# Normalised attention rows on ScalarE, z's low half moved, 15 row places, and attention added in three groups

### Which function is being tuned?

```python
x = L0_attn_x                                     # 2 x 1024 x 256
xn = _layernorm(x, axis=-1)
# attention, 16 heads of 16
q = k = elu(xn @ Wqk + bqk)                       # by heads
v = silu(xn @ Wv + bv);  u = silu(xn @ Wu + bu)
kv = einsum('bhnd,bhne->bhde', k, v)
out = einsum('bhnd,bhde->bhne', q, kv)            # back to rows of 256
attn = (u * (_layernorm(out) * ln_g + ln_b)) @ Wo + bo
# experts
probs = softmax(xn @ gate_w.T);  w, idx = top_k(probs, 2);  w = w / w.sum()
ffn = sum over the two experts e of w_e * ((silu(xn @ w1[e].T) * (xn @ w3[e].T)) @ w2[e].T)
return x + attn + ffn
```

### Which lines change?

The normalised rows are computed by ScalarE from a scale and a shift (one more small VectorE operation in `center`), in the iteration after the one in which the pair begins, ahead of that iteration's `silu`; their halves follow there, `n_hi` right behind, and `n_lo` ahead of `h_mul`. `z_lo` stands right behind `h_mul`, ahead of `h_lo`. The gathered rows have 15 places instead of 13; for this, the first five expert outputs lie elsewhere, in places of their own, and the later ones share 12 places (before, all shared 16). The eight pairs are added to the output in groups of three, three and two, ahead of expert adds 15, 21 and 25; before, they were two groups of four, ahead of 17 and 25.

```diff
-RING = 16
+RING = 12
-GX = 13
+GX = 15
...
-FIN_AFTER = {PAIR_AT[4 * i + 3] + 4: (4 * i, 4 * i + 4) for i in range(NP // 4)}
+FIN_AFTER = {PAIR_AT[min(i + 3, NP) - 1] + 4: (i, min(i + 3, NP)) for i in range(0, NP, 3)}
...
+        nshift = view(area, 3612, [2])
...
-        ysb = [view(area, at, [D]) for at in (0, 256, 3616)] + [view(xrow_words, 256 * r, [D]) for r in range(2)]
-        ysb = ysb + [view(regions, E * WCOLS + 256 * r, [D]) for r in range(RING - EARLY_Y)]
-        grow = [xrow_words[:, 512 + 264 * r:512 + 264 * r + D + 2] for r in range(GX)]
+        ysb = [view(area, at, [D]) for at in (0, 256, 3616, 2048, 2304)]
+        ysb = ysb + [view(regions, E * WCOLS + 256 * (r % RING), [D]) for r in range(ST - EARLY_Y)]
+        grow = [xrow_words[:, 264 * r:264 * r + D + 2] for r in range(GX)]
...
-                                     ysb[t % RING], None, compute_op=ALU.add).then_inc(y_added[t % 2], 16)
+                                     ysb[t], None, compute_op=ALU.add).then_inc(y_added[t % 2], 16)
...
-                if t >= RING:
+                if t >= EARLY_Y + RING:
                     act.wait_ge(y_added[t % 2], 16 * (2 + (t - RING) // 2))
...
+            def n_rows(p):
+                act.wait_ge(nshift_ready, p + 1)
+                wait(act, nl_ready, p)
+                for j in range(2):
+                    a.activation(n32[:, j, :], ps_c1[:, j * D:(j + 1) * D], ACT.Identity, bias=nshift[:, j:j + 1],
+                                 scale=rstd2[:, j:j + 1]).then_inc(n_ready, 1)
...
                 if phase(t, 2) is not None:
                     y_norm(phase(t, 2))
+                if phase(t, 1) is not None:
+                    n_rows(phase(t, 1))
+                    n_hi(phase(t, 1))
                 if t < ST:
                     silu(t)
...
-                if phase(t, 0) is not None:
-                    n_hi(phase(t, 0))
...
             def center(p):
 
                 dve.wait_ge(o_done, p + 1)
+                wait(dve, n_ready, 2 * p)
...
-            def n_rows(p):
-                wait(dve, nl_ready, p)
-                for j in range(2):
-                    v.tensor_scalar(n32[:, j, :], ps_c1[:, j * D:(j + 1) * D], mv2[:, j, 0:1],
-                                    rstd2[:, j:j + 1], ALU.subtract, ALU.mult).then_inc(n_ready, 1)
+                v.scalar_tensor_tensor(nshift, mv2[:, :, 0:1].rearrange("p t a -> p (t a)"), -1.0, rstd2,
+                                       ALU.mult, ALU.mult).then_inc(nshift_ready, 1)
...
                 wait(dve, zl_ready, p)
+                if p == 0:
+                    for i in range(2):
+                        dve.wait_ge(y_added[i], 16 * (1 + (EARLY_Y + 1 - i) // 2))
...
+                if phase(t, 1) is not None:
+                    n_lo(phase(t, 1))
                 h_mul(t)
                 if phase(t, 3) is not None:
                     finish(phase(t, 3))
-                if phase(t, 0) is not None:
-                    n_rows(phase(t, 0))
-                h_lo(t)
-                if phase(t, 0) is not None:
-                    n_lo(phase(t, 0))
                 if phase(t, 2) is not None:
                     z_lo(phase(t, 2))
+                h_lo(t)
```

More of the change, by code:

```diff
@@ L269, in build @@
         n_ready = sem("n_ready")
+        nshift_ready = sem("nshift_ready")
         nh_ready = sem("nh_ready")
@@ L588, in y_out @@
                     act.wait_ge(w_lo, 2 * E)
-                if t >= RING:
+                if t >= EARLY_Y + RING:
                     act.wait_ge(y_added[t % 2], 16 * (2 + (t - RING) // 2))
-                a.activation(ysb[t % RING], ps_y[t % 2][:, 0:D], ACT.Copy, scale=gates[:, t:t + 1]
+                a.activation(ysb[t], ps_y[t % 2][:, 0:D], ACT.Copy, scale=gates[:, t:t + 1]
                              ).then_inc(y_ready, 1)
@@ L598, in u_gates @@
                 a.activation(fin(p), fin(p), ACT.Silu).then_inc(gates_ready, 1)
+            def n_rows(p):
[4 more added lines that the diff above has]
+                                 scale=rstd2[:, j:j + 1]).then_inc(n_ready, 1)
             def n_hi(p):
                 act.wait_ge(n_ready, 2 * (p + 1))
-                if p == 0:
-                    for turned in kT_done:
-                        act.wait_ge(turned, 8 * (TT // CH))
                 wait(act, nT_done, p)
```

### What does the profiler show before the change?

The page is one execution under the profiler, slowest core; times in us unless marked ns, Lnnn a source line. Parts: engine busy times, 40 slices in busy tenths (PEclk is TensorE's granted clock), DMA queues, the critical chain, the costliest instruction groups (busy, mean ns, idle before and its releaser), DMA issues.

```text
span 295.8 us, 8355 instructions
## 1 busy us (share of the span) xinstructions
PE 243.7 (82%) x3092; PEld 210.7 (71%) x3092; DVE 193.6 (65%) x482; ACT 153.0 (52%) x287; POOL 138.2 (47%) x130
## 2 busy tenths in 40 slices
PE   0326998999938899988889889899899999999930
PEld 0116466665427898878879779788799999999920
DVE  3899589969984767889687696696843433433300
ACT  2866545888883676445445553554462344433320
POOL 6356031877001035437445336445268566247571
PEclk9999999999975999999999999999999999999985
DMA  6999679488994226555445443459455669664442
GB/s 195 400 427 429 275 254 319 95 196 118 323 274 92 47 45 101 88 78 72 72 74 58 77 83 46 76 81 140 60 92 100 100 104 137 85 91 55 52 59 35
DMA packets 43659, 40.72 MB, mean 138 GB/s; under 512 B 31330, under 2 KB 40546, under 8 KB 42436
## 3 DMA queue, kind: packets, MB, share of 16 engines
q0 software_dynamic: 10400, 17.10, 34.3%
q1 hardware_dynamic: 33220, 23.09, 27.6%
HBM read 23.12 MB, written 11.94 MB: 119 GB/s over the span
## 4 chain that ended last, share of the span: by engine, by line
PE 37%; DVE 36%; ACT 12%; issue 8%; DMA 3%; POOLq 1%; SPq 0%; ACTq 0%; POOL 0%; DVEq 0%
PE bank L1153 16%; PE bank L1170 11%; ACT regions L505 4%; PE bank L1209 4%; DVE regions L919 4%; DVE regions L715 4%; DMA area<-x 3%; PE bank L1043 3%; ACT regions L579 3%; DVE regions L924 3%; DVE area L945 2%; DVE un L679 2%; DVE area L934 2%; DVE newton L657 2%; DVE area L950 2%
## 5 line engine op out<-in xcount | busy, mean ns | idle before, releaser
L1153 PE MATMUL bank<-regions 128*128 128x128 f16 x1872 | 112.9, 221 | 3.5 <-issue 2.8
L1153 PEld LDWEIGHTS bank<-regions 128*128 x1872 | 108.6, 99 | 6.4 <-issue 5.9
L423 POOL DMA_INDIRECT xrow<-halves,from_row x39 | 44.8, 1148 | 44.2 <-DVE gates L913 21.4
L579 ACT ACTIVATE regions<-regions 128x512 f16<-128x512 f32 x39 | 24.6, 630 | 72.8 <-PE bank L1170 55.0
L444 POOL DMA_INDIRECT out<-regions,to_row x24 | 38.5, 1604 | 47.9 <-issue 26.1
L1170 PE MATMUL bank<-regions 128*128 x468 | 57.3, 273 | 0.2 <-DVE regions L924 0.2
L924 DVE TENSOR_TENSOR regions<-regions 128x512 f16<-128x512 f32 x39 | 27.0, 691 | 36.4 <-ACT regions L579 36.4
L1170 PEld LDWEIGHTS bank<-regions 128*128 128x128 f16 x468 | 44.5, 98 | 5.1 <-DVE regions L924 0.5
L919 DVE SCALAR_TENSOR_TENSOR regions<-bank,regions 128x512 f32<-128x512 f32 x39 | 26.8, 688 | 23.1 <-PE bank L1153 19.0
L444 POOL DMA_INDIRECT out<-area,to_row x9 | 14.7, 1634 | 31.1 <-DVE gates L913 22.8
L574 ACT ACTIVATE regions<-bank 128x512 f32<-128x512 f32 x39 | 23.1, 593 | 9.5 <-PE bank L1153 9.5
(11 more groups left out here) (151 smaller groups left out, 323.7 us busy)
## 6 DMA issues: line engine op xcount, KB each, us to landing
regions<-wexp SPq DMA_DIRECT2D x8, 1536.0 KB, 17.0
halves<-xrow POOLq DMA_DIRECT2D x2, 1032.0 KB, 10.5
out<-un POOLq DMA_DIRECT2D x8, 256.0 KB, 6.5
area<-x SPq DMA_DIRECT2D x2, 768.0 KB, 8.2
regions<-wattn SPq DMA_DIRECT2D x1, 1032.0 KB, 11.2
xrow<-halves,from_row POOLq DMA_INDIRECT x39, 3.9
regions<-xrow SPq DMA_TRANSPOSE x39, 3.2
area<-x SPq DMA_DIRECT2D x1, 512.0 KB, 3.6
```

The source lines that it names most:

```text
L423: g.indirect_dma_start(grow[t % GX], None, halves, bass.IndirectOffsetOnAxis(ap=from_row[:, t:t + 1], axis=0)).then_inc(gathered[t % GX], 16)
L579: a.activation(hT[t % 2][:, 0, :], sh[t % 2], ACT.Copy).then_inc(hh_ready, 1)
L1153: last = mm(banks[t % 2][:, c * P:(c + 1) * P], block_of(e, w, at, P), xg[t % XG][:, KD * d + k, :], start=(k == 0 and n == 0), stop=(k == ...
```

### What were the times without the change?

| | |
|---|---|
| median of 3 executions | 297.34 us (295.88 to 298.04) |
| the profiled execution's own time | 297.55 us |
| its span in the profile | 295.8 us |
| TensorE busy (matmul) | 243.7 us, 82% |
| VectorE busy | 193.6 us, 65% |
| ScalarE busy | 153.0 us, 52% |
| GpSimd busy | 138.2 us, 47% |
| the chain that ended last | TensorE 37%, VectorE 36%, ScalarE 12%, issue 8%, DMA 3% |
| granted TensorE clock from 110 to 270 us | 1.00 of full speed |
| TensorE busy from 150 to 170 us / from 230 to 250 us | 17.68 us / 20.00 us of 20 |

### What was predicted before the run?

TensorE, waiting for VectorE once a pair, was taken as the limit from 120 to 223 us, and GpSimd's adds at the end. Gains of 9 plus 1.5, about 10.5 us, gave 287.0 us, range 283.0 to 292.5.

### Did it help?

The edit saved 1.3% of the run time.

Over twenty executions of each, the changed kernel takes 294.27 us (median) and the kernel before 297.36 us. The ratio is 0.987 with a 95% interval of 0.984 to 0.990; it leaves out the seven slowest executions of the changed kernel (295.08 to 298.11 us), though the clock granted in them is like that of the others, and with them the medians give 0.990. The change makes the kernel faster by about 1%, 3.1 us by the medians, where 10 us were forecast; the time lies above the range of 283.0 to 292.5 us. The profiled execution took 292.13 us, with a span of 290.3 us.

The account below looks back on a forecast made before the run.

Parts of the forecast that it names:

- TensorE waited once a pair for z's low half, and this wait would go: Projection, 120 to 223 us: 8.7 us in seven waits; z's low half ends about 1.5 us earlier, against 1.2 late.
- Gain there 9 us: TensorE from 120 to 223 us: seven or eight waits of 1.2 us removed, about 9 us gained.
- no new wait: TensorE: ScalarE takes some 1.7 us more a pair ahead of silu, but being half idle delays nothing on TensorE.
- The tail follows TensorE and gains another 1.5 us: GpSimd's adds at the end: they move earlier with TensorE's 9 us, plus 1.5 us, about 10.5 us together.
- the additional stop be worked off while attention lasts: GpSimd: three stops total 34 instead of 26 us, but the first comes early and is absorbed in slower iterations with pairs.
- the last stop begin 9 us earlier and end 1 to 3 us earlier still: GpSimd's last stop: starts some 9 us earlier with TensorE, ends 1 to 3 us earlier still by two pairs less.
- The forecast's prices: GpSimd's stops for attention's adds: 13.1 us for four pairs, 11.9 for three, 10.6 for two.
- The forecast's other side: ScalarE's rows re-form the old-length VectorE-ScalarE chain and the additional stop reaches the tail: near 301 us; slower by over 1%, 0.06.
- the additional stop pushed into the tail: GpSimd's end: the additional stop of 8 us is not worked off but moves into the tail.
- That the 15 places for gathered rows do nothing: Places for gathered rows: 15 remove no wait the trace shows; 12 output places suffice for a lag of six tiles.

Follow-up runs that it names:

- changed, second trace: The changed kernel run once more, word for word, beside the kernel before on the same chip: 294.51 us against 297.16 us, ratio 0.990.

### Why the forecast of 287.0 us was wrong

The measured cause, first: the changed order of VectorE's work lets TensorE finish about 6 us earlier, and the third stop for attention's adds takes about 3 us of that back by leaving GpSimd further behind at the end. With the order of the changed kernel and two groups of four pairs the kernel took 291.4 us, with the third group 294.5 us on the same chip; in the kernel before the three groups alone made 301.4 us out of 296.8 us.

**TensorE waited once a pair for z's low half, and this wait would go: right.** It was 8.7 us in seven waits, and the trace after has none. In one pair of the trace z's low half ends 1.2 us ahead of the projection. It comes 2.1 us earlier in its iteration, not 1.5: the forecast counted the rows and their low half as taken out of its way and left out that the low half of the hidden values (0.68 us), too, now stands behind it.

**Gain there 9 us: mis-sized.** TensorE's stretch with attention pairs fell from 103.1 to 96.9 us, 6.2 us. The forecast took the removed wait as the gain, with no new wait. The trace shows 1.4 us for the rows that ScalarE now makes (once, at the second pair), 0.6 us for the finished pair, and 1.4 us more that it puts to issue. With z's low half moved alone, and the rows left on VectorE, the stretch was 95.9 us and the time 291.1 us, ratio 0.982: this part gives all of TensorE's gain. So the wait for ScalarE, which the forecast had excluded, accounts for about 1 us of the missing 2.8; the other 1.8 us were missing with the low half moved alone too, where 0.6 us for the finished pair and 1.3 us more of issue came in. With the rows moved alone, the stretch was 98.8 us and the time 295.5 us, since six waits of 0.4 us were left.

**The tail follows TensorE and gains another 1.5 us: wrong, and the larger error.** The forecast let the additional stop be worked off while attention lasts, the last stop begin 9 us earlier and end 1 to 3 us earlier still. The last stop's first transfer came 1.9 and 2.1 us earlier in two executions, not 9. The table has, in us, its start and how far adds of expert tiles came behind their data; add 24 is the last one ahead of the stop, add 25 the first behind it, add 38 the last of all.

| kernel | last stop's first transfer | add 24 | add 25 | add 38 | from add 25 to 38 |
|---|---|---|---|---|---|
| before | 243.7 | 5.5 | 18.9 | 3.9 | 31.4 |
| before, three groups | 250.6 | 11.7 | 22.7 | 8.2 | 31.8 |
| changed | 241.8 | 10.2 | 20.2 | 5.9 | 32.0 |
| changed, second trace | 241.6 | 10.2 | 22.5 | 8.0 | 31.8 |
| changed, two groups | 237.2 | 6.6 | 18.8 | 5.5 | 33.0 |
| before, z's low half moved alone | 236.1 | 7.4 | 20.2 | 6.0 | 32.0 |
| before, the rows moved alone | 241.3 | 7.4 | 20.5 | 7.4 | 33.3 |
| changed, attention not added | none | 2.0 | 2.1 | 4.3 | 48.5 |

Two steps failed:

- The second stop is not worked off. Behind the first one a tile took TensorE 5.2 to 5.9 us and an add with its gather takes 3.2 to 3.3 us, so add 20 was only 3.4 us (2.0 us in the kernel before with three groups) behind its data. Behind the second one TensorE delivers a tile every 3.99 us, and one of the next three adds takes about 6 us instead of 3.3, presumably because the adds of the expert before have to land first. From add 21 to add 24 GpSimd took 11.2, 11.4 and 13.0 us in three traces, against TensorE's 12.0. So of the 12.0 to 12.3 us by which add 21 was late, 10.2 to 11.7 us were left when the last stop began.
- The shorter last stop gives little back. The forecast's prices, from a stop's first transfer to the next expert add, were near the measured ones: 8.8 to 11.0 us for two pairs (forecast 10.6), 10.0 to 10.5 for three (11.9), 12.0 to 13.1 for four at the last stop. But GpSimd makes no further add behind the last one, whose landing it awaits, and that one was issued 4.2 to 5.4 us ahead of the last stop's first transfer. From the last expert add ahead to the first behind, two pairs took 14.0, 15.0 and 16.4 us, three pairs 14.2 to 15.2 us in six stops of three traces, and four pairs at the last stop 16.1, 16.8, 17.0 and 17.35 us. Splitting eight pairs into three groups instead of two buys some 2 us at the last stop, and the additional one puts adds 9 to 10 us back.

From add 25 to the last one GpSimd took 31.4 to 33.3 us wherever there were stops, against TensorE's 46.3 to 46.4; so 13 to 15 us of delay are worked off, and what is above stays to the end. The kernel before had nothing to give away here: its last add was 3.9 us behind its data, and 4.3 us where attention wasn't added at all (289.6 us). Even with two groups the tail doesn't quite follow a faster TensorE: the last add is then 5.5, 6.0 and 7.4 us behind.

The sum as measured: 6.2 us from TensorE, less 2 to 4 us of additional delay at the end, is 2 to 4 us; the medians differ by 3.1 and 2.7 us in two comparisons. How much of the additional delay is the third stop's differs from trace to trace (the last add comes 0.4 and 2.5 us further behind than with two groups); the 3 us are those of the medians. The forecast's other side, a ring over ScalarE and VectorE of the old length, was not seen; its other half, the additional stop pushed into the tail, is what happened. That the 15 places for gathered rows do nothing was not tested alone; no wait for a gathered row is among TensorE's in either trace, and the changed kernel with two groups is no faster than the one with z's low half moved alone (291.4 and 291.1 us).

The Trainium skill, page DMA: Bandwidth & Descriptors, section on the anatomy of one DMA on the GpSimd path, fits 2.0 us and a part by bytes (436 KB a us) to such a transfer and says that the fixed part is mostly completion. By it, as an estimate, a pair of 256 KB takes 2.6 us. The traces agree in kind, a stop being mostly fixed, and not in size: the last six of the pairs' adds landed in 5.9 us (median) in the changed kernel, two or three in flight and each adding to what is in memory. The measured landings decide.

### What carries over to other kernels?

Where a queue is stopped to drain and restart, count the stop from the last transfer before it to the first behind it: here two transfers cost nearly what four did, and one stop more cost more than the shorter last one gave. A stop is free only where the producer is slower than the queue by enough to work it off before the next one or the end; to see it, follow how far each transfer is behind its data, from stop to stop. And when VectorE delivers something late, try its place in the order first: one moved operation gave what the move of work to another engine did not improve.

### What did the runs show of the hardware?

The adds of expert tiles start 2.0 to 3.3 us behind their data even when GpSimd is never behind and a tile comes every 3.99 us; at the end, with three close together, 4.3 us. The landing of one such add took 3.8 us (median). Where GpSimd is behind, two issues are mostly 1.9 to 2.3 us apart, about half of that, as this kernel keeps two in flight, and 4.3 to 5.1 us at two places of the tail (adds 28 and 32), where the profile shows a wait for a landing. The stop for the same two pairs took 14.0 us in one execution and 16.4 us in another, with the same instructions and the same pace of TensorE; the executions of the changed kernel also spread more (290.6 to 298.1 us in twenty) than those of the kernel before (294.8 to 299.1 in twenty) or of the changed one with two groups (290.4 to 292.0 in six). Whether the one comes from the other isn't shown, and what sets the difference in a single execution stays open.
